# A gated-convolution block: one half of each front convolution moved to another engine

### What is the reference?

```python
x_t = transpose(layernorm(x))                      # channels x positions
gate = sigmoid(depthwise_conv1d(x_t, gate_w, gate_b))    # 7 taps
cand = tanh(depthwise_conv1d(x_t, cand_w, cand_b))       # 7 taps
gated = gate * cand
h = decay_scan(gated, exp(log_decay))              # h[s] = decay * h[s-1] + gated[s]
y = transpose(h) @ out_w.T + out_b + residual
y = y * rsqrt(mean(y * y) + eps) * norm_w
x1 = x + layernorm(y)
q, k, v = split(layernorm(x1) @ w_qkv)             # then attention, experts, last norm
```

### Which lines change?

The gate's convolution stays on TensorE for channels 0 to 127 alone. Its channels 128 to 255 are computed on VectorE into a new tile gconv, in the places where VectorE computed the candidate's second half. The candidate's channels 128 to 255 are computed on GpSimd, which has no fused multiply-add here: seven multiplications (into cand and two product tiles in turn) and six additions per chunk. GpSimd's work on chunk c may begin when the candidate's tanh of chunk c-1 is done.

```diff
@@ gpsimd
+            pool.wait_ge(s["ut_done"], DH * CHUNKS)
+            pool.wait_ge(s["ones"], 3)
+            def conv(c):
+                def times_tap(k):
+                    out = product[:, k % 2, :] if k else cand[:, 1]
+                    n = c * (TAPS - 1) + k
+                    if k:
+                        ge(pool, s["ptap"], n - 2)
+                    else:
+                        ge(pool, s["tanh_c"], DH * c)
+                    pool.tensor_scalar(out, uT[:, 1, c * CHUNK + k:(c + 1) * CHUNK + k], taps[:, 1, 1, k:k + 1], None,
+                                       ALU.mult).then_inc(s["product"], 1)
+                times_tap(0)
+                times_tap(1)
+                for k in range(1, TAPS):
+                    if k + 1 < TAPS:
+                        times_tap(k + 1)
+                    pool.wait_ge(s["product"], c * TAPS + k + 1)
+                    ge(pool, s["ptap"], c * (TAPS - 1) + k - 1)
+                    pool.tensor_tensor(cand[:, 1], cand[:, 1], product[:, k % 2, :], ALU.add).then_inc(s["ptap"], 1)
+            for c in range(CHUNKS):
+                conv(c)
@@ scalar, tanhs
                 for h in range(DH):
-                    act.wait_ge(s["tap"], (c + 1) * DH * TAPS)
+                    act.wait_ge(*((s["tap"], (c + 1) * TAPS), (s["ptap"], (c + 1) * (TAPS - 1)))[h])
...
-                for h in range(DH):
-                    act.wait_ge(s["gate_conv"], c * DH + (h + 1))
+                for h, (conv, count, x) in enumerate(((s["gate_conv"], 1, G), (s["gtap"], TAPS, gconv))):
+                    act.wait_ge(conv, c * count + count)
                     ge(act, s["gated"], DH * (c - 1))
-                    act.activation(tanh_g[:, b, h], G[h][:, :], ACT.Tanh, bias=bias[:, 0, h:h + 1], scale=0.5)\
+                    act.activation(tanh_g[:, b, h], x[:, :], ACT.Tanh, bias=bias[:, 0, h:h + 1], scale=0.5)\
@@ vector
-            for h in range(DH):
-                for k in range(TAPS):
-                    dve.tensor_scalar(diag[:, h, k], ident[:, :], taps[:, 0, h, k:k + 1], None, ALU.mult)\
+            for k in range(TAPS):
+                dve.tensor_scalar(diag[:, k], ident[:, :], taps[:, 0, 0, k:k + 1], None, ALU.mult)\
@@ vector, conv
                 for k in ks:
-                    for h in range(DH):
...
+                    if k == 0:
...
+                    else:
+                        dve.wait_ge(s["tap"], c * TAPS + k)
+                        dve.scalar_tensor_tensor(cand[:, 0], uT[:, 0, ds(c * CHUNK + k, CHUNK)], taps[:, 1, 0, k:k + 1],
+                                                 cand[:, 0], ALU.mult, ALU.add).then_inc(s["tap"], 1)
+                        dve.wait_ge(s["gtap"], c * TAPS + k)
+                        dve.scalar_tensor_tensor(gconv[:, :], uT[:, 1, ds(c * CHUNK + k, CHUNK)], taps[:, 0, 1, k:k + 1],
+                                                 gconv[:, :], ALU.mult, ALU.add).then_inc(s["gtap"], 1)
@@ tensor, stage1
-                for h in range(DH):
-                    ge(pe, s["tanh_g"], DH * (c - 1) + (h + 1))
-                    for k in range(TAPS):
-                        mm = pe.matmul(G[h][:, :], diag[:, h, k], uT[:, h, ds(c * CHUNK + k, CHUNK)],
-                                       start=(k == 0), stop=(k == TAPS - 1))
-                    mm.then_inc(s["gate_conv"], 1)
+                ge(pe, s["tanh_g"], DH * (c - 1) + 1)
+                for k in range(TAPS):
+                    mm = pe.matmul(G[:, :], diag[:, k], uT[:, 0, ds(c * CHUNK + k, CHUNK)],
+                                   start=(k == 0), stop=(k == TAPS - 1))
+                mm.then_inc(s["gate_conv"], 1)
```

More of the change, by code:

```diff
@@ L105, in front_phase @@
         decay = m.sb("decay", [P, 2, DH])
-        diag = m.sb("diag", [P, DH, TAPS, P])
+        diag = m.sb("diag", [P, TAPS, P])
         wout = m.sb("wout", [P, DH, D])
@@ L111, in front_phase @@
         cand = m.sb("cand", [P, DH, CHUNK])
+        gconv = m.sb("gconv", [P, CHUNK])
+        product = m.sb("product", [P, 2, CHUNK])
         tanh_c = m.sb("tanh_c", [P, 2, DH, CHUNK])
@@ L127, in front_phase @@
         vt = m.sb("vt", [P, TPC, HEADS, HD + 1])
-        G = [m.ps(f"G{h}") for h in range(DH)]
+        G = m.ps("G")
         Y = [m.ps(f"Y{h}") for h in range(2)]
@@ L134, in front_phase @@
             "passed x_even x_odd consts ident0 ident1 exp_done diag_done ones stats1 mom var1 sd1 rstd1 us_done tr1 "
-            "ut_done ub_done gate_conv tap tanh_g tanh_c gated scan proj y ssq z stz mvz a1 sdz a2 r x1 stx mvx "
+            "ut_done ub_done gate_conv tap ptap product gtap tanh_g tanh_c gated scan proj y ssq z stz mvz a1 sdz a2 r x1 stx mvx "
             "a3 sdx a4 u2 tr2 u2T qk v hi low vt x1_st u2_st qk_st v_st").split()}
@@ L302, in _ @@
             dve.wait_ge(s["ident1"], 1)
-            for h in range(DH):
-                for k in range(TAPS):
-                    dve.tensor_scalar(diag[:, h, k], ident[:, :], taps[:, 0, h, k:k + 1], None, ALU.mult)\
-                       .then_inc(s["diag_done"], 1)
+            for k in range(TAPS):
+                dve.tensor_scalar(diag[:, k], ident[:, :], taps[:, 0, 0, k:k + 1], None, ALU.mult)\
+                   .then_inc(s["diag_done"], 1)
             dve.wait_ge(s["stats1"], TILES)
@@ L344, in conv @@
                 for k in ks:
-                    for h in range(DH):
[L346 to L355, removed]
+                    if k == 0:
+                        ge(dve, s["tanh_c"], DH * c)
+                        dve.tensor_scalar(cand[:, 0], uT[:, 0, ds(c * CHUNK, CHUNK)], taps[:, 1, 0, 0:1], None,
+                                          ALU.mult).then_inc(s["tap"], 1)
+                        ge(dve, s["tanh_g"], DH * c)
+                        dve.tensor_scalar(gconv[:, :], uT[:, 1, ds(c * CHUNK, CHUNK)], taps[:, 0, 1, 0:1], None,
+                                          ALU.mult).then_inc(s["gtap"], 1)
+                    else:
[5 more added lines that the diff above has]
+                                                 gconv[:, :], ALU.mult, ALU.add).then_inc(s["gtap"], 1)
             def taps_of(*ks):
@@ L469, in _ @@
                     transpose1(2 * i + (2 + b), i + 1, b)
-            pe.wait_ge(s["diag_done"], DH * TAPS)
+            pe.wait_ge(s["diag_done"], TAPS)
             pe.wait_ge(s["ut_done"], DH * CHUNKS)
```

### What did one profiled run look like?

How to read it: one execution, slowest core, us unless ns; L and a number is a source line. 1 busy time by engine, 2 the same in 40 slices (tenths; PEclk the granted TensorE clock), 3 DMA queues, 4 the chain that set the end, 5 groups by cost and what they waited for, 6 DMA issues and landing times. The chain is left out here.

```text
span 2741.4 us, 50959 instructions
## 1 busy us (share of the span) xinstructions
PE 2171.7 (79%) x19172; PEld 985.2 (36%) x19173; DVE 1991.8 (73%) x2421; ACT 1451.7 (53%) x1966; POOL 483.7 (18%) x495
## 2 busy tenths in 40 slices
PE   4888649899999999999999999984720889999900
PEld 2444312222222222222222222221620678999800
DVE  7766427888898898899999999920740998444467
ACT  2344315676777777777877778883110323333222
POOL 3000041110110000000000000001036895000075
PEclk9999857999999999999999999996855899999955
DMA  2122252303002002002000000001632431111162
GB/s 81 39 78 78 78 101 38 53 22 52 21 19 52 4 19 50 5 19 34 19 4 4 4 2 3 4 3 48 178 112 96 144 128 45 47 50 46 36 218 92
DMA packets 103012, 145.61 MB, mean 53 GB/s; under 512 B 8880, under 2 KB 85424, under 8 KB 102576
## 3 DMA queue, kind: packets, MB, share of 16 engines
q1 hardware_dynamic: 86000, 97.71, 13.9%
q0 software_dynamic: 12608, 41.18, 4.5%
q10 hardware_dynamic: 4224, 4.19, 0.5%
HBM read 79.23 MB, written 63.70 MB: 52 GB/s over the span
## 5 line engine op out<-in xcount | busy, mean ns | idle before, releaser
L790 DVE TENSOR_REDUCE a_mx<-a_R 128x2 f32<-128x1024 f32 (+1 forms) x1024 | 1187.9, 1205 | 174.7 <-PE a_R L853 89.2
L747 ACT ACTIVATE a_P<-a_R 128x1024 f32<-128x1024 f32 (+3 forms) x1152 | 1088.9, 954 | 376.4 <-PE a_R L833 350.9
L878 PE MATMUL a_O<-a_P,a_V 128*17 128x256 f32 (+4 forms) x8960 | 697.9, 384 | 25.7 <-ACT a_P L747 10.9
L849 PE MATMUL a_R<-a_K,a_Q 48*128 48x512 f16 (+3 forms) x2304 | 436.8, 376 | 86.2 <-DMA a_V<-v_d 31.5
L833 PE MATMUL a_R<-a_Q,a_K 49*128 49x512 f16 (+3 forms) x2304 | 438.7, 378 | 23.2 <-DVE a_mx L790 16.5
L729 POOL TENSOR_SCALAR_AFFINE_SELECT a_P<-a_P 128x256 f32<-128x256 f32 x256 | 104.5, 408 | 1372.2 <-ACT a_P L747 1372.2
L1329 ACT ACTIVATE e_g<-e_H,e_bias 128x256 f32<-128x256 f32 x320 | 132.1, 472 | 305.6 <-PE e_H L1392 190.9
L833 PEld LDWEIGHTS a_R<-a_Q,a_K 49*128 49x128 f16 x2304 | 111.2, 93 | 505.6 <-issue 254.4
L878 PEld LDWEIGHTS a_O<-a_P,a_V 128*17 128x17 f32 x8960 | 152.0, 96 | 288.5 <-issue 224.3
L1409 PE MATMUL e_Y<-e_W,e_gT 128*128 x1920 | 224.4, 279 | 21.5 <-DVE e_gT L1356 21.5
L1392 PE MATMUL e_H<-e_xT,e_W 128*128 128x256 f16 x1920 | 217.9, 274 | 5.3 <-DVE e_xT L1345 5.3
(11 more groups left out here) (198 smaller groups left out, 1543.3 us busy)
## 6 DMA issues: line engine op xcount, KB each, us to landing
stage<-in_w POOLq DMA_DIRECT2D x12, 1024.0 KB, 7.7
places_d<-a_zero POOLq DMA_DIRECT2D x10, 1024.0 KB, 5.1
e_x<-places_d SPq DMA_DIRECT2D x40, 256.0 KB, 2.7
ys_d<-e_y SPq DMA_DIRECT2D x40, 256.0 KB, 2.2
qk_d<-f_parts SPq DMA_DIRECT2D x8, 1024.0 KB, 5.4
a_Q<-qk_d SPq DMA_DIRECT2D x48, 128.0 KB, 5.2
a_K<-qk_d SPq DMA_DIRECT2D x48, 128.0 KB, 8.6
v_d<-f_vt SPq DMA_DIRECT2D x8, 544.0 KB, 2.9
```

The costliest lines, as they stand in the source:

```text
L747: act.activation(Pt[:, n % P_SLOTS, :, c0:], R[:, 2 * slot:2 * slot + 2, c0:], ACT.Exp, scale=HD ** -0.5 / (QK_SCALE * QK_SCALE)).then_inc ...
L790: dve.tensor_reduce(row.rearrange("p (b a t) -> p b a t", b=2, a=2)[:, :, pr, t], R[:, 2 * slot:2 * slot + 2, 0:width], AX.X, ALU.max).the ...
L849: mm = pe.matmul(R[:, 2 * slot + b, at:at + width], queries(q)[rows, pair, t * P:(t + 1) * P], Kt[rows, pair, kk * CHUNK:kk * CHUNK + widt ...
L878: mm = pe.matmul(O[h * VW:h * VW + HD + 1, cols], V[:, kk * TPC + j, g * GROUP + h, :], Pt[:, (2 * step + h // 2) % P_SLOTS, h % 2, cols], ...
```

### How fast was the old version?

| what | value |
|---|---|
| time, median of 3 runs | 2745.57 us (2741.01 to 2749.1) |
| the profiled execution's own time | 2743.15 us |
| its span in the profile | 2741.4 us |
| TensorE busy | 2171.7 us (79%) |
| VectorE busy | 1991.8 us (73%) |
| ScalarE busy | 1451.7 us (53%) |
| GpSimd busy | 483.7 us (18%) |
| from 220 to 260 us: TensorE, VectorE, GpSimd busy | 35.45, 27.63, 0.00 us of 40 |

### Faster or slower?

New time over old: 1.0138, so slower.

| | before | after |
|---|---|---|
| time, median of 4 runs each | 2746.32 us | 2782.69 us |
| range | 2741.01 to 2749.1 | 2780.38 to 2788.47 |
| span of the profiled execution | 2741.4 us | 2778.8 us |
| start of attention's memsets (L707, now L734), right behind the front phase | 375.3 us | 419.4 us |
| from there to the end | 2366.1 us | 2359.4 us |

The ratio is 1.0138, with a 95% interval of 1.0115 to 1.0161. The kernel became slower by about 36 us. In the two profiled executions the front phase lost 44.1 us, and the rest, whose code did not change, gave back 6.7 us.

The account below looks back on a forecast made before the run. VectorE's chain, held up by GpSimd, was taken to bound the front's chunks, with TensorE's freed time worth nothing. Seven chunks' 49 us and the first's 8 gave +57 us, less about 5: 2797 us, range 2762 to 2830.

Parts of the forecast that it names:

- Freed TensorE time brings nothing: Middle chunks: halving the 12.18 us gate matmuls frees about 6 us of TensorE that nothing waits for; no gain counted.
- The engines exclude each other, for two-input operations too: Front chunks: GpSimd and VectorE take turns on every VectorE operation reading only on-chip memory outside PSUM; twelve operations should collide.
- the cost per collision: Middle chunk: GpSimd's 12.7 us, hidden only by about 2 us idling and 2.7 us residues, delays the last residue about 8 us.
- 8 us for the first chunk: First chunk: GpSimd's 12.7 us and VectorE's taps of 12 x 0.74 us run in sequence, about 8 us more.
- 49 less 5 for the others: Other seven chunks: 7 x 7 = 49 us lost, less about 5 for chunks at the ends with little to collide.

### Why was the prediction right?

The forecast was slower by 51 us, 2797 us within 2762 to 2830 us; it came out slower by 36 us, at 2782.7 us.

**The cause.** GpSimd's operations hold up VectorE's in the stretch of the chunk that decides when the projection comes. This is shown: with GpSimd's thirteen operations left out and all else of the change kept, the kernel took 2741.4 us, as before the change (ratio 0.999), and VectorE's multiply-adds fell from 1128 and 993 ns back to 744 ns. With only GpSimd's additions it lost about 24 us, with only its multiplications about 10. A smaller part has another cause: in the first chunk ScalarE's tanh waited 4.89 us for GpSimd's own result. No later chunk but the second, with 0.40 us, shows such a wait.

**Freed TensorE time brings nothing: right for the middle chunks.** The prediction said that the gate's matmuls ran beside a VectorE chain that ended later, the one from y (projection and residual) to u2 (the input of the query, key and value matmuls). After the change the gate takes 6.17 us instead of 12.18, TensorE idles 7.06 us in front of the next transposes, and the stretch from y to u2 is 14.1 us as before. Without GpSimd's work the halved gate moved the time by less than can be measured, though the granted clock in the middle of the front fell from 0.91 and 0.96 to 0.83 and 0.82. Two limits to this came out. In the first chunk the gate was waited for before the change (1.90 us), and without GpSimd's work the front ended 3.4 us earlier than before. And with the gate's second half back on TensorE beside GpSimd's work, the time was 2796 us, 14 us more than the change. Of this 5.6 us arose in the front: the last residue (VectorE's step on the query and key tiles, which the twelve matmuls of the value tile wait for) comes late and leaves TensorE waiting 2.08 us, and those matmuls then took 4.3 to 4.5 us instead of 2.86 in five chunks, against only two in the changed kernel. The rest arose in attention and behind it, and why is open.

**The engines exclude each other, for two-input operations too: right in the main.** The kernel before showed this only for a one-input operation. The additions alone stretched two gated products from 1.29 to 2.96 us. Memsets on GpSimd, which read nothing, left gated products, scans and multiply-adds at full speed and slowed only the one-input multiplications of tap 0, from 0.48 to 0.97 and 1.25 us. The kernel with these memsets still took 2751.2 us, 9 us more than before. The Trainium skill, "SBUF — State Buffer", "Who interferes with whom", says just this: a VectorE instruction with two SBUF inputs contends with a GpSimd instruction that reads SBUF, not with one that only writes it.

**The term that was too large: the cost per collision.** The step was to let all of GpSimd's 12.7 us per chunk stand in VectorE's way, less some 5 us hidden in idle time and behind residues, which gave a residue 8 us late. It was 4.0 us late in the middle chunk of the timeline. Two errors went against each other there. GpSimd's work is longer than forecast: a multiplication takes 1.56 us and more, not the 0.8 us scaled from a select, an addition 1.28 us (forecast 1.18), and all thirteen spread over 20.1 us. But a multiplication held up a VectorE multiply-add for at most 0.43 us of its 1.56; an addition held one up for about 1.0 us (multiply-adds of up to 1795 ns against 744). And much of GpSimd's work met no VectorE operation that it could hold up: of the six additions one fell into VectorE's idle time, one mostly beside a residue, which kept its 0.68 us, and the last two behind the last residue. Added up over that chunk, VectorE's operations from the gated product to the last residue took 4.7 us longer, 2.1 us of it beside multiplications and 2.5 us beside additions, and 0.6 us of idle time was used up: 4.1 us. That the range held although the single terms were off is in part luck. The same page of the Trainium skill, "SBUF: two separate sides", says that whichever of the two starts first has the ports for the whole instruction and the other "fully blocks". That is near for the additions, 1.0 of 1.28 us, and does not hold for these multiplications, 0.43 of 1.56; the measurement decides.

**The sum.** In the front the forecast was 8 us for the first chunk and 49 less 5 for the others, 52 us. Measured: 8.0 us at the first gate tanh and 44.1 us by the end of the front. The first of these agrees by luck. The forecast let GpSimd's 12.7 us and VectorE's taps run one after the other; in fact they ran side by side, VectorE was done at 70.8 us, and the tanh waited until 76.7 us for GpSimd, whose thirteen operations alone took 20.9 us. The missing 8 us are the smaller price of the other chunks: 5.5 and 6.5 us for the next two, 3.9 to 4.7 us for three in the middle, and 6.0 and 5.6 us for the last two, where the V matmuls ran 1.6 us longer at the lower clock. The other 7 us came back behind the front: from there to the end the trace has 2359.4 us after and 2366.1 us before. Attention, from its first score matmul to its last store, took 1496.3 us before and 1485.6 after. In the four variants with half a gate on TensorE and GpSimd's work left out, replaced or cut down it took 1488.4, 1492.5, 1488.7 and 1485.8 us, in the one with the full gate 1492.3. That hints that an easier front leaves attention a better clock (0.60 and 0.85 in its first two stretches of 50 us before, 0.69 and 0.97 after). But the two groups overlap, with one run of each kernel, so the cause of this part stays open.

### What carries over to other kernels?

Before work goes to a GpSimd that the profile shows idle, look at what VectorE does at the same moments: here 20 us of GpSimd work per chunk delayed a dense VectorE stretch by 4 us, through additions of two tiles more than through multiplications (about 24 against 10 us when each ran alone). The residues, which read one operand from PSUM, took 0.69 us at most beside all of it. GpSimd operations that only write left VectorE's two-input operations alone, but held up its one-input ones and lengthened the chunk by 1.6 us. Look also at who waits for GpSimd's result: at the start of the pipeline, with nothing else to do meanwhile, its thirteen operations took 20.9 us, and the chunk waited for them. An engine relieved beside a longer chain gives nothing back: read in the timeline what ends last, not which share of busy time is highest.

### What did the runs show of the hardware beyond what was expected?

A 128x512 float32 multiplication by a per-partition scalar takes 1.56 us on GpSimd, longer than the addition of two such tiles (1.28 us), and yet it held up a VectorE multiply-add for under a third of that (0.43 us). That the number of its inputs makes the difference is not shown. No run tried a fused multiply-add on GpSimd.

VectorE runs about three multiply-adds in the time of one GpSimd multiplication and one addition, so they do not simply take turns one operation at a time. Timeline of the changed kernel, its first chunk:

```profile
64.25 1.48 POOL L235 TENSOR_TENSOR f_cand<-f_cand,f_product 128x512 f32<-128x512 f32 x1
64.53 1.75 DVE L382 SCALAR_TENSOR_TENSOR f_gconv<-f_uT,f_taps,f_gconv 128x512 f32<-128x512 f32 x1
65.82 1.88 POOL L226 TENSOR_SCALAR f_product<-f_uT,f_taps 128x512 f32<-128x512 f32 x1
66.19 1.17 DVE L379 SCALAR_TENSOR_TENSOR f_cand<-f_uT,f_taps,f_cand 128x512 f32<-128x512 f32 x1
67.29 0.74 DVE L382 SCALAR_TENSOR_TENSOR f_gconv<-f_uT,f_taps,f_gconv 128x512 f32<-128x512 f32 x1
67.67 1.48 POOL L235 TENSOR_TENSOR f_cand<-f_cand,f_product 128x512 f32<-128x512 f32 x1
```

The one that starts with the addition takes 1.75 us, the one that starts 0.37 us into the multiplication 1.17, and the third, which starts with that multiplication still running, 0.74 us: no wait at all. GpSimd's operations are stretched too, to 1.48 and 1.88 us.
